# Attention among the heads of a token: products that also stream the next positions' columns

## What was changed

In `scores`, the product of position i streams the keys of positions i to i + 3 (up to the end of the block), so 128 moving columns instead of 32, and writes 128 columns of PSUM; the three extra groups of 32 hold products with the wrong queries and are overwritten by the products of the next positions. In `weigh`, the product of position i streams the probabilities of i and i + 1, 64 columns instead of 32, in the same way. The queries of blocks 0, 1 and 2 are masked by GpSimd alone. TensorE's wait for the values of v stands at the head of the first weighing instead of ahead of the scores of block 2.

```diff
--- before.py
+++ after.py
@@ -2270,6 +2270,7 @@
     PER_BANK = BACK // RING
     BACKS = QC * H // BACK
     ON_ACT = range(0, B // 2)
+    SHARED = 3
     FIRST_W = range(2, 2 + KC)
     V = 2
     SCORED_AFTER = (1, 2)
@@ -2344,6 +2345,12 @@
             return query_blocks[:, m % 2, :, b, :], spread[0][:, :, tokens(m)].rearrange("p h t -> p t h"), \
                 own[:, 0, b:b + 1]
 
+        def past(i, n):
+
+
+
+            return min(i + n, BLOCK)
+
         def back_bank(n):
             return core.turns[:] if n % 2 == 0 else core.quad[:, 0:RING, :]
 
@@ -2403,7 +2410,7 @@
                     if m >= RING:
                         pool.wait_ge(score_ready, m - 1)
                     for b in range(B):
-                        if b not in ON_ACT:
+                        if m < SHARED or b not in ON_ACT:
                             out, source, own_rows = masked(m, b)
                             ins = pool.tensor_scalar(out, source, own_rows, None, ALU.mult)
                     ins.then_inc(queries_pool, 1)
@@ -2505,10 +2512,7 @@
                 act.wait_ge(consts_loaded, 64)
 
                 def mask_queries(m):
-                    if m == 0:
-                        act.wait_ge(spread_loaded[0], 16 * B * QC * KC)
-                    if m >= RING:
-                        act.wait_ge(score_ready, m - 1)
+                    act.wait_ge(score_ready, m - 1)
                     for b in ON_ACT:
                         out, source, own_rows = masked(m, b)
                         ins = act.activation(out, source, ACT.Copy, scale=own_rows)
@@ -2517,7 +2521,7 @@
                 def exponent(m):
                     act.wait_ge(shifted_ready, m + 1)
                     act.activation(probs[:, m % 2, :], shifted[:, m % 2, :], ACT.Exp).then_inc(probs_ready, 1)
-                    if m + RING < BLOCKS:
+                    if SHARED <= m + RING < BLOCKS:
                         mask_queries(m + RING)
 
                 def copy_out(m):
@@ -2527,8 +2531,6 @@
                         act.copy(context[:, :, at:at + BLOCK].rearrange("p h t -> p t h"),
                                  by_token(core.outp[s][0:B * WIDE, :])).then_inc(out_copied, 1)
 
-                mask_queries(0)
-                mask_queries(1)
                 act.wait_ge(blank, 2)
                 for c in range(KC):
                     for i in range(HALVES):
@@ -2564,27 +2566,32 @@
                 def scores(m):
                     if m == 0:
                         pe.wait_ge(spread_loaded[1], 16 * B * QC * KC)
-                    pe.wait_ge(queries_act, m + 1)
+                    if m >= SHARED:
+                        pe.wait_ge(queries_act, m - SHARED + 1)
                     pe.wait_ge(queries_pool, m + 1)
                     if m >= RING:
                         pe.wait_ge(shifted_ready, m - 1)
                     for i in range(BLOCK):
                         for s in range(QC):
                             rows = slice(s * ROWS, (s + 1) * ROWS)
-                            last = pe.matmul(score_of(m)[:, s, i * H:(i + 1) * H],
+                            last = pe.matmul(score_of(m)[:, s, i * H:past(i, 4) * H],
                                              query_blocks[rows, m % 2, i, :, :].rearrange("p b h -> p (b h)"),
-                                             spread[1][rows, :, m * BLOCK + i], start=True, stop=True)
+                                             spread[1][rows, :, m * BLOCK + i:m * BLOCK + past(i, 4)]
+                                             .rearrange("p h t -> p t h"), start=True, stop=True)
                     last.then_inc(score_ready, 1)
 
                 def weigh(m):
+                    if m == 0:
+                        pe.wait_ge(proj_free, use_of(3, 0, 0) + RING)
+                        pe.wait_ge(v_moved, KC * HALVES)
                     pe.wait_ge(probsT_ready, m + 1)
                     for s in range(QC):
                         if m:
                             pe.wait_ge(out_copied, (m - 1) * QC + s + 1)
                         for i in range(BLOCK):
-                            last = pe.matmul(core.outp[s][0:B * WIDE, i * H:(i + 1) * H],
+                            last = pe.matmul(core.outp[s][0:B * WIDE, i * H:past(i, 2) * H],
                                              value_blocks[:, s * HALF + m * BLOCK + i, :, :].rearrange("p b d -> p (b d)"),
-                                             probsT[:, m % 2, s, i, :], start=True, stop=True)
+                                             probsT[:, m % 2, s, i:past(i, 2), :], start=True, stop=True)
                         last.then_inc(out_ready, 1)
 
                 norm.tensor(pe)
@@ -2594,8 +2601,6 @@
                         project(j, c)
                         if j == V and c in SCORED_AFTER:
                             scores(SCORED_AFTER.index(c))
-                pe.wait_ge(proj_free, use_of(3, 0, 0) + RING)
-                pe.wait_ge(v_moved, KC * HALVES)
                 for m in range(BLOCKS):
                     if m + RING < BLOCKS:
                         scores(m + RING)
```

## The computation

```python
def _L1_attn_ref(hidden_states, wq, bq, wk, bk, wv, bv, wl, bl):
    H, D = (32, 16)
    q = (hidden_states @ wq.T + bq).reshape(B, S, H, D)
    k = (hidden_states @ wk.T + bk).reshape(B, S, H, D)
    v = (hidden_states @ wv.T + bv).reshape(B, S, H, D)
    scores = jnp.einsum('bshd,bstd->bsht', q, k) / np.sqrt(D).astype(np.float32)
    probs = jax.nn.softmax(scores, axis=-1)
    context = jnp.einsum('bsht,bstd->bshd', probs, v).reshape(B, S, E)
    return context
...
x = x + _L1_attn_ref(_layernorm(x, axis=-1), L1_attn_wq, ...)
```

## The kernel as it stood

| | |
|---|---|
| time, median of 3 runs | 2515.59 us (2512.19 to 2515.69) |
| the profiled execution: its own time, its span | 2520.16 us, 2518.4 us |
| mean granted TensorE clock | 0.944 |
| PE busy | 2372.2 us (94%), 13576 instructions |
| PEld busy (weight loads, beside PE) | 2005.8 us (80%) |
| DVE, ACT, POOL busy | 57%, 43%, 35% |
| first scores of this part, last weighing | 1884.7 us, 2011.1 us |

### One profiled run, no edit

One profiled execution on the slowest core, in us unless ns is written; L12 is line 12 of the kernel. 1 busy time (PEld: TensorE's weight loads), 2 busy tenths in 40 slices (PEclk: granted clock), 3 DMA queues, 4 the chain that ended last, 5 costly groups with the idle time before them and its releaser, 6 DMA issues. The chain is left out here.

```text
span 2518.4 us, 39116 instructions
## 1 busy us (share of the span) xinstructions
PE 2372.2 (94%) x13576; PEld 2005.8 (80%) x13576; DVE 1446.6 (57%) x2894; ACT 1093.9 (43%) x2565; POOL 878.6 (35%) x894
## 2 busy tenths in 40 slices
PE   7999999999999999979999999799899979999977
PEld 5888888888888888758888888588678967888855
DVE  5666666666666666666666666532444255666644
ACT  4444444444444444455544444300134226566531
POOL 6333333333333323225343342222323025455432
PEclk9999999999999999989999999899896579999978
DMA  4111111100111110021111110110150020100011
GB/s 135 41 41 40 40 40 40 34 21 30 40 40 40 40 40 9 9 77 59 43 50 42 42 33 1 59 53 23 34 151 1 1 65 14 29 17 14 1 27 37
DMA packets 83903, 97.42 MB, mean 39 GB/s; under 512 B 9056, under 2 KB 60384, under 8 KB 83808
## 3 DMA queue, kind: packets, MB, share of 16 engines
q1 hardware_dynamic: 83808, 96.15, 12.8%
HBM read 89.84 MB, written 6.29 MB: 38 GB/s over the span
## 5 line engine op out<-in xcount | busy, mean ns | idle before, releaser
L107 PE MATMUL quad<-self_w_lo,self_hT_hi 128*128 128x512 f32 (+1 forms) x1024 | 353.4, 345 | 0.0
L109 PE MATMUL quad<-self_w_hi,self_hT_hi 128*128 128x512 f32 (+1 forms) x1024 | 346.4, 338 | 0.0
L108 PE MATMUL quad<-self_w_hi,self_hT_lo 128*128 128x512 f32 (+1 forms) x1024 | 345.9, 338 | 0.0
L392 POOL TENSOR_TENSOR self_ms<-self_ss,self_epsilon 128x4 f32<-128x4 f32 x128 | 69.0, 539 | 546.5 <-DVE self_ss L465 542.3
L108 PEld LDWEIGHTS quad<-self_w_hi,self_hT_lo 128*128 128x128 f32 x1024 | 195.1, 191 | 24.1
L107 PEld LDWEIGHTS quad<-self_w_lo,self_hT_hi 128*128 128x128 f32 x1024 | 195.0, 190 | 23.8
L109 PEld LDWEIGHTS quad<-self_w_hi,self_hT_hi 128*128 128x128 f32 x1024 | 194.9, 190 | 21.6
L543 ACT ACTIVATE self_sq<-self_tok 128x512 f32<-128x512 f32 x128 | 80.8, 631 | 292.1 <-DVE self_tok L458 292.1
L554 ACT ACTIVATE self_probs<-quad,self_nmax 128x256 f32<-128x256 f32 x256 | 121.6, 475 | 187.8 <-DVE self_nmax L474 187.8
L1522 POOL TENSOR_SCALAR latent_probs<-latent_probs,latent_rsum 128x320 f32<-128x320 f32 x128 | 137.6, 1087 | 171.7 <-DVE latent_rsum L1580 171.7
L604 PE MATMUL quad<-self_kT,self_qT 128*128 128x256 f32 x512 | 150.4, 381 | 3.6 <-ACT self_probs L554 2.8
(11 more groups left out here) (333 smaller groups left out, 6522.1 us busy)
## 6 DMA issues: line engine op xcount, KB each, us to landing
self_raw<-in_L_attn_Wq_dram SPq DMA_DIRECT2D x16, 512.0 KB, 3.8
self_raw<-in_L_attn_Wk_dram SPq DMA_DIRECT2D x16, 512.0 KB, 4.9
self_raw<-in_L_attn_Wv_dram SPq DMA_DIRECT2D x16, 512.0 KB, 5.8
self_raw_o<-in_L_attn_Wo_dram SPq DMA_DIRECT2D x16, 512.0 KB, 6.5
context_raw_q<-in_L_xattn_q_dram SPq DMA_DIRECT2D x8, 1024.0 KB, 5.5
context_raw_o<-in_L_xattn_o_dram SPq DMA_DIRECT2D x8, 1024.0 KB, 5.3
experts_raw<-in_L_experts_dram SPq DMA_DIRECT2D x8, 1024.0 KB, 5.3
latent_raw<-in_L_xattn_q_dram SPq DMA_DIRECT2D x4, 768.0 KB, 5.0
```

The source lines that it names most:

```text
L107: pe.matmul(out, a_hi, b_lo, start=start, stop=False)
L108: pe.matmul(out, a_lo, b_hi, start=False, stop=False)
L109: return pe.matmul(out, a_hi, b_hi, start=False, stop=stop)
```

## Forecast, written ahead of the run

TensorE, always busy but at half clock, was taken as the bound: 42 us from scoring and weighing, 3.13 from the wait, some 6 from projections and masking, less 1, sum -50 us; 2466 us, range 2452 to 2490.

## On the chip

Run time went down by 1.2%.

The changed kernel takes 2484.02 us, median of 4 runs (2481.49 to 2488.47), beside 2515.64 us for the kernel before: a ratio of 0.9879, 95% interval 0.9861 to 0.9897. That is 31.6 us less. The forecast was 49.6 us less, at 2466; the time lies inside its range of 2452 to 2490.

What follows compares the result with a forecast made beforehand.

Steps and rivals of the forecast that it cites:

- The main cause: In scoring and weighing, wider streams keep TensorE's clock at 2.4 GHz instead of 1.2; faster overall, chance 0.88.
- That the products were not bound by streaming: In scoring and weighing, a record costs 59 ns at full clock, while streaming 32 columns needs some 27 ns.
- The cost of weighing: In weighing with 64 columns, still about 60 ns a record, 3.9 us a block, against 7.3 at half clock.
- The cost of scoring: In scoring with 128 columns, the two halves overlap mostly: about 4.4 us a block, between 3.8 and 7.
- What was to be gained ahead of the third block of scores: Before block 2's scores: 3.13 us idle removed, some 6 us from projections and masking, less 1 for wider first blocks.
- That the other engines stay hidden: During scoring and weighing, VectorE, ScalarE and GpSimd need under 6 us a block and stay hidden.
- The way to a slower kernel: Clock stays at 0.50: scoring takes 13.6 us a block instead of 7.04, time about 2550 us; slower, chance 0.09.

## Afterwards

### Why the prediction had the cause right and the gain too large

**The main cause.** The change is faster because TensorE's granted clock stays at 1.00 (2.4 GHz) through scoring and weighing, where it was 0.50 (1.2 GHz), with the engine busy 10.00 us of 10 in both cases. With the streams put back to 32 columns, and the moved wait and the masking kept, the clock was 0.50 again, a block of weighing 7.44 us instead of 4.13, and the kernel took 2506.4 us instead of 2484.0. With the wider streams alone, in the kernel before, it took 2489.2 us, where the kernel before took 2516.3. The forecast named this cause, and that it would be a gain, of 49.6 us; 31.6 were measured.

**That the products were not bound by streaming: right.** A float32 product leaves two records of TensorE in the trace. The forecast took a cost of 59 ns a record at full clock, against 27 ns for streaming 32 columns. At full clock a block of scores takes 3.77 us with 32 columns and 3.77 us with 64, and weighing 4.13 us with 32 and with 64. Up to 64 columns the wider stream is free.

**The cost of weighing: right.** It was put at 3.9 us a block; it is 4.06.

**The cost of scoring: wrong, and this is nearly the whole miss.** It was put at 4.4 us a block, from two premises. One was that a 64-row record of 128 columns streams for half as long as a 128-row record of 256, 109 ns. The other was that the two halves, on different rows of the array, overlap mostly. The second is right, the first is not. With the halves one after the other, records started 0.22 us apart at a granted clock of 1.00, twice the 109 ns; alternating, two started every 0.22 us. A pair costs 0.22 us, and a block of 32 pairs, the last six of them narrower, 6.6 us. Eight blocks at 6.6 instead of 4.4 us are 17.6 us of the 18.0 that the forecast was off by. Two small terms came on top, the weighing (8 x 0.16 us) and a wait of 0.61 us near its end. With 64 columns in scores a block took 3.77 us and the kernel 2468.6 us, close to what had been forecast for 128.

The Trainium skill, TensorE: Matmul & The Clock Gate, in "Why this matters for your kernels", says that small products on distinct groups of rows run concurrently, starting at most 4 ns apart, and that a single product on 32 rows takes as long as one on all 128. The trace agrees that they run concurrently; the starts of most pairs lie 3 to 10 ns apart. A step from 32 rows to these 64 would not hold: a float32 record on 64 rows takes 0.22 us for 128 columns, one on 128 rows 0.22 us for 256 columns.

**What was to be gained ahead of the third block of scores: right but for the same cost.** The gap of 3.13 us went, the first scores came 1.5 us earlier, and the projections between the first scores ran at full clock. Forecast was 8 us net; 3.6 were measured, because the first two blocks of scores cost 6.66 us each and not 4.4. That is part of the same 17.6 us. The 1.5 us are of one trace; in the five others with the same masking they were 2.5 to 2.9.

**That the other engines stay hidden: right.** In the 10.65 us of a block of scores and one of weighing VectorE, ScalarE and GpSimd work 3.7, 5.2 and 4.0 us, and TensorE waited 0.61 us once, at the end. With 64 columns in scores the blocks are shorter, and there one wait of 1.53 us for ScalarE did appear.

**The way to a slower kernel: not taken, and priced wrongly.** The forecast said that if the clock stayed at 0.50, a block of scores would take 13.6 us and the kernel about 2550. The clock did not stay there. Where it did so for 3 us, after the gap of 3.13 us in the kernel with the wider streams alone, pairs of 128-column records started 0.22 us apart as at full clock, and that block took 6.73 us. So at half clock a wide block would not have taken 13.6 us; an estimate from this pace is 6.7 us, less than the 7.04 of the narrow one. With the two halves of scoring one after the other, a block did take 13.3 us and the kernel 2561.6, 46 us above the kernel before, but that is no proof of this branch. The records started 0.22 us apart in the 3 us at full clock too: the lost overlap of the halves made the block dear, and that the figures lie close is chance. The clock fell to 0.50 there as well, 3 to 6 us after each block's start.

### What to carry to other kernels

A TensorE that is busy all the time may still run at half clock: read the granted clock beside the busy share, and where it is 0.50, look for short products that cost more than their stream. Columns that are computed and overwritten are then free up to that cost, and they can keep the clock up. Beyond it they cost time: here 64 columns in scores did all that 128 did, 15 us cheaper. Price a product on part of the rows from rows of its own kind, and let neighbours lie on different rows.

### What the runs showed of the hardware

- A float32 record of 64 rows by 128 columns holds its half of the array for 0.22 us, as long as one of 128 rows by 256 columns does the whole. It does so at a granted clock of 1.00 and of 0.50 alike, with the halves one after the other (0.22 us from start to start at both) and with the halves alternating (a block took 6.73 us with 3 us of it at 0.50, and 6.66 at 1.00). What sets this rate stays open; each record brings its own weight load, and whether the load or the stream binds was not tried.
- Float32 records that stream 64 columns or fewer cost 59 ns in scores (3.77 us / 64) and 63 ns in weighing (4.06 / 64) at full clock, with 32 columns as with 64. At half clock it is 110 and 114 ns with 32 columns (7.04 / 64 and 21.97 / 192), about twice, so this cost goes with the array's clock, unlike the one above.
- The clock fell with TensorE busy 10.00 us of 10: after float32 products of 32 columns, and after 64-row products that followed one another on the same rows. The same 64-row products, alternating between the halves, kept it at 1.00, and after a gap it came back from 0.50 to 1.00 within one block of them. The Trainium skill, TensorE: Matmul & The Clock Gate, Part 1, says that the gate is set by how busy the engine has been of late; these runs show that the busy share of the profile's records is not that measure.
- A wait of 1.53 us ahead of a block of 64-column scores came with a fall of the clock that cost another 4.5 us. A wait of 3.13 us ahead of a block of 128-column scores came with a fall too, and that block was only 0.07 us dearer. Whether the waits alone caused the falls was not tried.
